# First feed-forward: norm factors folded into centred stage weights, normalised parts turned by DMAs

## The chip, the cores and the metric

The kernel runs on one core of one Trainium2 chip. The metric is the device time in microseconds of one execution, the median over the runs. A profiled execution lasts a little longer than its span, the time from the first recorded instruction to the last. Engines: TensorE (PE; its weight loads are PEld), VectorE (DVE), ScalarE (ACT), GpSimd (POOL), and SyncE (SP), which issues the DMAs here.

## The reference, cut to what matters

x has 4 batches of 512 tokens with 256 features. Layer 0 is attention with 16 heads, then the feed-forward that the change touches; layer 1 is attention and a gated feed-forward. Each half is entered by a layer norm with a scale and shift per batch, and left by a gated addition to x. The first feed-forward, on the modulated x:

```python
amp = jax.nn.sigmoid(x @ amp_w + amp_b)
ph = jnp.tanh(x @ ph_w + ph_b) * math.pi
h = (jnp.cos(ph) + jnp.sin(ph)) * amp
for l in range(2):
    e = h @ ent_w[l] + ent_b[l]
    ent = e @ ent_pw[l] + ent_pb[l]
    h = _layer_norm(h + ent, ln3_g[l], ln3_b[l])
    t = jnp.einsum('bsd,pdf->pbsf', h, path_w[l]) + path_b[l][:, None, None, :]
    mod = jnp.cos(phase[l]) + jnp.sin(phase[l])
    interf = jnp.sum(t * mod[:, None, None, :], axis=0)
    h = _layer_norm(h + interf, ln4_g[l], ln4_b[l])
```

## The kernel before

Every large product is done in fp16 with operands split in two parts, hi and lo: a_hi b_hi + a_hi b_lo + a_lo b_hi (`split3`, line 99). Between the norms the feed-forward is linear, so each of its four stages is one 256x256 weight (identity + ent_w ent_pw, or identity + the sum of the path weights times their phase factors) and one bias row. A unit is one stage of one batch; there are 16, in the order of `kk = 4 * stage + batch`.

The block starts behind the attention. In it:

- *Projections.* `ln1` normalises and modulates two batches at a time (lines 270 to 326). `z(b)` multiplies batch b with the amplitude and phase weights (24 matmuls of 512 columns), and ScalarE writes sigmoid and tanh (line 1381). TensorE's order is `ent_product(0)`, the transposes of batches 0 and 1, z(0), the other transposes, z(1) to z(3), `ent_product(1)`. `ent_product` (lines 1485 and 1488) is ent_w ent_pw in fp32 into bank 4, and a bias row from 8 matmuls with one column into bank 5.
- *Stage weights.* VectorE multiplies the path weights by the phase factors (lines 1614 and 1617), then `stage_weight` builds a weight (copy or sum, identity, row, lo part; lines 1627 to 1648); ScalarE writes the hi part (line 1387). ScalarE's order is z_act(0), hi parts of the norm, weight_hi(0), z_act(1), weight_hi(1), z_act(2), and so on. The fourth weight comes behind the sine.
- *Sine.* VectorE brings the angle into range (lines 1663 and 1665), ScalarE loads the sine table and takes the sine, VectorE multiplies by the amplitude (line 1671), ScalarE writes `hT_hi` (line 1403), GpSimd `hT_lo` (line 1331). GpSimd does `gg`, `gate` and `x` (lines 1316 to 1326) before that.
- *Units.* `product` on TensorE does four tiles of 128 tokens, each of six matmuls and two with one row for the bias (line 1524), into two of six banks. VectorE takes statistics from PSUM (line 1686, then the six small operations of lines 341 to 349), GpSimd the power -0.5 and the mean times it (lines 1337 and 1339), ScalarE writes the normalised tile in fp32 (line 1418), TensorE turns it with eight transposes into banks 6 and 7 (line 1542), in the middle of the product two units on. VectorE applies gain and shift on the way out of PSUM (line 1705), ScalarE writes hi (line 1429), GpSimd and VectorE lo (lines 1348 and 1710). So 12 of 16 units are turned; the last four are gated and added to x (lines 1247 and 1255). A loop of three units in three slots holds this order (`units`).
- *What follows.* `ln2` normalises batches 0 and 1 for layer 1 as soon as x is there (line 270 on, VectorE), then VectorE writes `wq_lo` (line 1726), and TensorE starts `projections(0)`.

SP's queue in this block holds loads only; the weight load `wq1` waits until all stage weights are ready. In the attention SP issues one DMA transpose per query tile (line 662), of 256 to 1024 columns in fp16: `parts` of 128x2w becomes `turned`.

## Time and profile before

| | us |
|---|---|
| median of 3 runs | 1014.81 (1009.68 to 1014.92) |
| profiled execution | 1012.59 |
| its span | 1010.8 |
| mean granted TensorE clock | 0.964 |
| TensorE busy | 918.7 (91%) |
| VectorE busy | 793.3 (78%) |
| GpSimd busy | 684.5 (68%) |
| ScalarE busy | 599.6 (59%) |

Busy time counts an engine's instructions over the whole span, so it is an average over the attention, which ends near 609 us, the first feed-forward (to about 782) and layer 1. The granted clock is a share of full speed. In the groups of instructions, the time behind the bar is the idle time of the engine ahead of them and what ended it.

### The profile page before, as it was taken

Reading aid. Unit: us, or ns where it says so; the run is one execution under the profiler, and the core shown is the slowest. Engines: PE = TensorE matmul, PEld = TensorE weight load, DVE = VectorE, ACT = ScalarE, POOL = GpSimd, SP = SyncE. Lnnn points to the kernel's source line nnn. Section 1 sums busy time; section 2 is a strip of 40 time slices with the busy share of each in tenths; the row PEclk is TensorE's granted clock in tenths of the full one; section 3 lists DMA queues with packets and bytes.
Section 4 is the critical chain, followed back from the end, with each engine's and each line's share of the span. In section 5 each row is a group of like instructions: output and inputs, shape, how many; then the busy total and the mean of one; then the engine's idle time right before and its main releaser. Section 6 shows DMA issues by size and latency. Waiting matters only on the chain. (4 is left out here: it accounts for less than half of the span.)

```text
span 1010.8 us, 18009 instructions
## 1 busy us (share of the span) xinstructions
PE 918.7 (91%) x5617; PEld 541.4 (54%) x5617; DVE 793.3 (78%) x1846; ACT 599.6 (59%) x1367; POOL 684.5 (68%) x815
## 2 busy tenths in 40 slices
PE   7989999999999999999999957688994979969998
PEld 4655555556555566555555534355662545634555
DVE  6878999988889988888887878997889945583222
ACT  4788777787777777677776733354454444424221
POOL 2678888989888899888987842894545523555231
PEclk9999999999999999999999978898996999979999
DMA  9546564344444344434446433001000000000001
GB/s 349 147 119 139 136 143 84 67 74 79 80 79 79 75 74 80 70 71 78 79 96 143 74 60 146 0 1 69 0 0 1 1 1 1 0 21 1 22 21 42
DMA packets 180852, 70.78 MB, mean 70 GB/s; under 512 B 173315, under 2 KB 173477, under 8 KB 179750
## 3 DMA queue, kind: packets, MB, share of 16 engines
q1 hardware_dynamic: 180774, 69.83, 31.0%
q8 instruction: 38, 0.62, 0.2%
q14 instruction: 40, 0.33, 0.1%
HBM read 25.74 MB, written 2.11 MB: 28 GB/s over the span
## 5 line engine op out<-in xcount | busy, mean ns | idle before, releaser
L713 POOL TENSOR_TENSOR parts<-prob,parts 128x512 f16<-128x512 f32 (+3 forms) x256 | 247.5, 986 | 15.0 <-ACT parts L779 5.0
L707 POOL TENSOR_SCALAR prob<-prob,sinv 128x512 f32<-128x512 f32 (+3 forms) x256 | 158.5, 619 | 76.5 <-DVE sinv L968 58.0
L788 ACT ACTIVATE prob<-prob,smin 128x512 f32<-128x512 f32 (+3 forms) x256 | 140.5, 550 | 54.1 <-DVE smin L959 54.1
L779 ACT ACTIVATE parts<-prob 128x512 f16<-128x512 f32 (+3 forms) x256 | 120.1, 469 | 59.9 <-POOL prob L707 47.4
L959 DVE CUSTOM_DVE_ANT_0 prob<-bank,alibi 128x512 f32<-128x512 f32 (+3 forms) x256 | 111.2, 487 | 15.6 <-PE bank L99 10.2
L1156 PE MATMUL bank<-turned,v_hi 128*128 128x128 f16 (+3 forms) x512 | 104.0, 303 | 10.9 <-DMA turned<-parts 10.8
L99 PE MATMUL bank<-hT_hi,wqk_hi 128*128 128x512 f16 x256 | 97.8, 382 | 0.4 <-DVE hT_lo L500 0.2
L99 PE MATMUL bank<-hT_lo,wqk_hi 128*128 128x512 f16 x256 | 97.6, 381 | 0.0
L99 PE MATMUL bank<-hT_hi,wqk_lo 128*128 128x512 f16 x256 | 97.5, 381 | 0.0
L888 DVE SCALAR_TENSOR_TENSOR q_lo<-bank,bcol,q_hi 128x512 f16<-128x512 f32 x64 | 47.9, 748 | 48.4 <-ACT q_hi L756 48.1
L929 DVE TENSOR_SCALAR onehot<-idx,entry,lutb 128x1072 f16<-128x1072 f16 x120 | 82.5, 729 | 0.1
L1141 PE MATMUL bank<-wo_hi,ctx_hi 128*128 128x256 f16 x256 | 70.5, 275 | 9.1 <-DVE ctx_lo L964 5.4
L1156 PE MATMUL bank<-turned,v_lo 128*128 128x128 f16 (+3 forms) x256 | 77.7, 304 | 0.0
L99 PE MATMUL bank<-k_hi,q_hi 128*128 128x512 f16 (+3 forms) x256 | 73.8, 301 | 4.3 <-DVE q_lo L888 3.9
L99 PE MATMUL bank<-k_lo,q_hi 128*128 128x512 f16 (+3 forms) x256 | 76.9, 300 | 0.0
L99 PE MATMUL bank<-k_hi,q_lo 128*128 128x512 f16 (+3 forms) x256 | 73.5, 300 | 0.0
L1141 PE MATMUL bank<-wo_hi,ctx_lo 128*128 128x256 f16 x256 | 70.6, 276 | 0.0
L1141 PE MATMUL bank<-wo_lo,ctx_hi 128*128 128x256 f16 x256 | 70.5, 275 | 0.0
L693 POOL TENSOR_TENSOR alibi<-dist,slopes 128x512 f32<-128x512 f32 x64 | 66.3, 1037 | 0.1
L771 ACT ACTIVATE ctx_hi<-bank,bcol 128x512 f16<-128x512 f32 x64 | 43.7, 683 | 33.7 <-PE bank L1156 32.9
L1950 POOL TENSOR_TENSOR mT_lo<-prod,mT_hi 128x512 f32 (+3 forms) x24 | 27.8, 1157 | 50.8 <-ACT mT_hi L1971 50.8
L1156 PEld LDWEIGHTS bank<-turned,v_hi 128*128 128x128 f16 x512 | 45.7, 99 | 28.3 <-DMA turned<-parts 16.2
(263 smaller groups left out, 2500.0 us busy)
## 6 DMA issues: line engine op xcount, KB each, us to landing
stage<-in_wqk SPq DMA_DIRECT2D x8, 512.0 KB, 4.1
turned<-parts SPq DMA_TRANSPOSE x256, 2.9
idx<-in_idx SPq DMA_DIRECT2D x1, 2144.0 KB, 14.1
stage<-in_wv SPq DMA_DIRECT2D x4, 512.0 KB, 6.1
stage<-in_wo SPq DMA_DIRECT2D x4, 512.0 KB, 4.1
gate<-gate_rows SPq DMA_DIRECT2D x4, 512.0 KB, 5.2
entwT<-in_entwT SPq DMA_DIRECT2D x2, 1024.0 KB, 7.4
entpw<-in_entpw SPq DMA_DIRECT2D x2, 1024.0 KB, 9.7
```

What stands on the lines that cost most here:

```text
L99: ins = pe.matmul(out, a, b, start=(i == 0), stop=(i == len(terms) - 1), **kw)
L693: g.tensor_tensor(alibi[slot][:], dist[:], slopes[:, ds(head, 1)].broadcast_to([P, S]), ALU.mult).then_inc(s_alibi, 1)
L707: g.tensor_scalar(part, part, sinv[:, t:t + 1], PS, ALU.mult, ALU.mult).then_inc(s_norm, 1)
L713: g.tensor_tensor(prob_part(1, t), prob[:, SOFF[t]:SOFF[t] + (t + 1) * P], prob_part(0, t), ALU.subtract).then_inc(s_plo0, 1)
L771: act.activation(ctx_hi[:], ctx_bank[:, :], ACT.Identity, bias=bcol[:, ds(2 * H + out_h, 1)]).then_inc(s_chi, 1)
L779: act.activation(prob_part(0, t), prob[:, SOFF[t]:SOFF[t] + (t + 1) * P], ACT.Copy).then_inc(s_phi0, 1)
L788: act.activation(part, part, ACT.Exp, bias=smin[:, t:t + 1], scale=-1.0, accum_out=ssum[:, t:t + 1]).then_inc(s_exp, 1)
L888: v.scalar_tensor_tensor(q_lo[:], q_bank[:, :], bcol[:, ds(head, 1)], q_hi[:], ALU.add, ALU.subtract).then_inc(s_qlo, 1)
L929: v.tensor_scalar(out, idx16[:, r * DCHUNK:(r + 1) * DCHUNK], entry[:, ds(m, 1)], lutb[:, 1 + part, ds(m, 1)], ALU.is_equal, ALU.mult).the ...
L959: v.tensor_tensor_reduce(prob[:, SOFF[t]:SOFF[t] + w], score_out[t], alibi[r % 2][:, S - w:S], 1.0 / (WS * WS), 3e38, ALU.add, ALU.min, sm ...
L1141: ins = pe.matmul(oa[t // 2][:, (t % 2) * D:(t % 2 + 1) * D], ch[:, t * P:(t + 1) * P], wh[:, out_h, :], start=(out_first and t % 2 == 0 a ...
L1156: ins = pe.matmul(ctx_bank[:, j * P:512], vp[:, slot, j, col:col + HD], turned_part(part, j), start=(j == 3 and i == 0), stop=(j == 0 and ...
```

## The change

- *Weights.* TensorE now builds the whole stage weight in PSUM: `stage_w(i)` adds the identity by a matmul, and for the path stages multiplies both path weights by `ident2` (sqrt(2) times the identity). ScalarE copies it out and sums its rows (`accum_out`), subtracts the mean over the outputs (a centred weight gives products with mean zero), and writes the hi part scaled by the gain of the norm ahead of it; VectorE does the mean and the lo part. `stage_row(i)` makes the bias row, with the shift of the norm ahead times the weight, and it is centred too (`bias_row`). GpSimd multiplies path weights and bias rows by the phase factors.
- *Angle.* VectorE's two operations a batch go; ScalarE takes abs(tanh - 0.25) behind each z_act, and the sine's own scale and bias do the rest. `hT_lo` is written by GpSimd (first half of the features) and VectorE (second).
- *Units.* No mean and no gain or shift is left, so the normalised tile is the PSUM tile times one factor a token. ScalarE writes `xn_hi`, VectorE `xn_lo`, both fp16 straight from PSUM, and SP turns each with one DMA transpose of 128x1024 into `fT_hi` and `fT_lo`. TensorE does products only, each batch in its own two banks, from code written out for the 16 units. Statistics have three small operations instead of six. Each engine goes through the units in order.
- *Order.* TensorE: z(1), stage_w(1), stage_row(0), z(2), stage_w(2), stage_row(1), z(3), stage_w(3), stage_row(2), stage_row(3). ScalarE: weight(0), z_act(1), weight(1), bias_row(0), z_act(2), weight(2), bias_row(1), z_act(3), weight(3), bias_row(2), bias_row(3), sine table. GpSimd: path products, sine `hT_lo`, `gg` and `gate`, then per unit the power and, in the first eight, two additions to x. VectorE: statistics(u), then low(u-1), or in the last stage gated(u-1). `wq1` and two more loads are issued behind unit 3's transposes.

The diff, cut to its core (removed lines are mostly left out):

```diff
@@ -1168,32 +1168,42 @@
...
+    hq = [b2w(f"hq{i}", [P, KT, S], F32) for i in range(2)]
+    xn_hi = [b2w(f"xn_hi{i}", [P, TB, D], F16) for i in range(2)]
+    xn_lo = [b2w(f"xn_lo{i}", [P, TB, D], F16) for i in range(2)]
+    assert b2w.pos[0] <= EXTRA
+    b2x = layout(EXTRA)
+    fT_hi = b2x("fT_hi", [P, B, TB, KT, P], F16)
+    fT_lo = b2x("fT_lo", [P, B, TB, KT, P], F16)
+    assert b2x.pos[0] <= WO
...
+            def turn(u):
+                st, b = stage_of(u)
+                for src, dst, sem in ((xn_hi, fT_hi, s_xh), (xn_lo, fT_lo, s_xl)):
+                    sp.wait_ge(sem, TB * u + TB)
+                    sp.dma_start_transpose(dst[:, b, :, :, :].rearrange("p t c q -> p (t c) q"),
+                                           src[u % 2][:].rearrange("p t d -> p (t d)")).then_inc(s_fT[b], 16)
+            sp.wait_ge(s_rlo, 4)
+            sp.wait_ge(s_wlo2, 4 * KT)
+            for u in range(B):
+                turn(u)
             sp.dma_start(wq1[:], A["wqkv1"]).then_inc(s_wq1, 16)
             sp.dma_start(wo1[:], A["wout1"]).then_inc(s_wq1, 16)
             sp.dma_start(boutb[:], bass.AP(tensor=A["rows"].tensor, offset=R_BOUT * D, ap=[[0, P], [1, D]])
                          ).then_inc(s_bout, 16)
+            for u in range(B, 3 * B):
+                turn(u)
             sp.wait_ge(s_xb, NT)
...
 
         @block.gpsimd
         def _(g):
...
+            g.wait_ge(s_path, 32)
+            g.wait_ge(s_ph, 4)
+            g.tensor_tensor(brows[0:1, LE:, :], brows[0:1, LE:, :], turnm[0:1, :, :], ALU.mult).then_inc(s_pathm, 1)
+            for l in range(LE):
+                for p_ in range(PWN):
+                    pw = path[:, l, p_, :, :]
+                    g.tensor_tensor(pw, pw, turnm[:, l * PWN + p_, :].unsqueeze(1).broadcast_to([P, KT, D]), ALU.mult
+                                    ).then_inc(s_pathm, 1)
+            for b in range(B):
+                g.wait_ge(s_hhi, KT * b + 1)
+                g.tensor_tensor(hT_lo[:, 0, b * S:(b + 1) * S], sigm[:, 0, b * S:(b + 1) * S],
+                                hT_hi[:, 0, b * S:(b + 1) * S], ALU.subtract).then_inc(s_hlo, 1)
             g.wait_ge(s_gate2, 16)
...
+            for u in range(NU):
+                st, b = stage_of(u)
+                tiles = slice(b * TB, (b + 1) * TB)
+                g.wait_ge(s_ve, u + 1)
                 g.tensor_tensor(rstd[:, tiles], vareps[:, tiles], mhalf[:, tiles], ALU.pow).then_inc(s_rs, 1)
...
+                if st < 3:
+                    for i in range(2 * u, min(2 * u + 2, NT)):
+                        xt = x[:, i, :]
+                        g.tensor_tensor(xt, xt, gate[:, i // TB * D:(i // TB + 1) * D], ALU.add).then_inc(s_xb, 1)
+            ln2.gpsimd(g, 0)
...
+                act.activation(th, th, ACT.Abs, bias=quarter[:, 1:2]).then_inc(s_wrap, 1)
+            def weight(i):
+                w, ps = wst[i % 2], w_bank(i)
+                act.wait_ge(s_wmm, i + 1)
...
+                for c in range(KT):
+                    act.activation(w[:, c, :], ps[:, c * D:(c + 1) * D], ACT.Copy, accum_out=wsum[:, i, c:c + 1]
+                                   ).then_inc(s_wf, 1)
+                act.wait_ge(s_wmean, i + 1)
+                for c in range(KT):
+                    act.activation(w[:, c, :], w[:, c, :], ACT.Identity, bias=wmean[:, i, c:c + 1]).then_inc(s_wc, 1)
+                for c in range(KT):
+                    act.wait_ge(s_wc, KT * i + c + 1)
+                    gain = WS if i == 0 else gcols[:, gain_col(i) + c:gain_col(i) + c + 1]
+                    act.activation(wst_hi[:, i, c, :], w[:, c, :], ACT.Copy, scale=gain).then_inc(s_whi2, 1)
+            def bias_row(i):
+                ps = w_bank(i)[0:1, 0:D]
+                act.wait_ge(s_rmm, i + 1)
+                if i:
+                    act.wait_ge(s_rlo, i)
+                act.activation(wrow[:], ps, ACT.Copy, accum_out=rsum[:, i:i + 1]).then_inc(s_rf, 1)
+                act.wait_ge(s_rmean, i + 1)
+                act.activation(wrow[:], wrow[:], ACT.Identity, bias=rmean[:, i:i + 1]).then_inc(s_rc, 1)
+                act.wait_ge(s_rc, i + 1)
+                act.activation(brow_hi[:, i, :], wrow[:], ACT.Copy, scale=WS).then_inc(s_rhi, 1)
...
+            for u in range(3 * B):
+                st, b = stage_of(u)
+                act.wait_ge(s_rs, u + 1)
+                if u > 1:
+                    before = u - 2
+                    act.wait_ge(s_fT[before % B], 32 * (before // B + 1))
...
+                    act.activation(xn_hi[u % 2][:, t, :], stage_bank(b, t), ACT.Copy, scale=rstd[:, i:i + 1]
+                                   ).then_inc(s_xh, 1)
...
+            def stage_w(i):
+                l = i // 2
+                ps = w_bank(i)
...
+                if i % 2 == 0:
+                    pe.wait_ge(s_ent[l], 32)
+                else:
+                    pe.wait_ge(s_pathm, 1 + PWN * (l + 1))
+                    pe.wait_ge(s_gcols, 3)
+                for c in range(KT):
+                    out = ps[:, c * D:(c + 1) * D]
+                    if i % 2 == 0:
+                        for kc in range(EC):
+                            pe.matmul(out, entwT[l][:, kc, c * P:(c + 1) * P], entpw[l][:, kc, :], start=(kc == 0),
+                                      stop=False, skip_group_check=True)
+                    else:
+                        for p_ in range(PWN):
+                            pe.matmul(out, ident2[:, :], path[:, l, p_, c, :], start=(p_ == 0), stop=False,
+                                      skip_group_check=True)
+                    ins = pe.matmul(out[:, c * P:(c + 1) * P], ident[:, :], ident[:, :], start=False, stop=True,
+                                    skip_group_check=True)
                 ins.then_inc(s_wmm, 1)
...
+            def stage_row(i):
+                l = i // 2
+                out = w_bank(i)[0:1, 0:D]
+                pe.wait_ge(s_wc, KT * (i + 1))
+                terms = []
+                if i % 2 == 0:
+                    terms += [(cols[:, C_ENTB + l * EC + kc:C_ENTB + l * EC + kc + 1], entpw[l][:, kc, :])
+                              for kc in range(EC)]
+                    terms.append((ident[0:1, 0:1], brows[0:1, l, :]))
+                else:
+                    terms += [(ident2[0:1, 0:1], brows[0:1, LE + l * PWN + p_, :]) for p_ in range(PWN)]
+                if i:
+                    shift = C_LN + LN_OF[i] + LE * KT
+                    terms += [(cols[:, shift + c:shift + c + 1], wst[i % 2][:, c, :]) for c in range(KT)]
+                for n, (a, w) in enumerate(terms):
+                    ins = pe.matmul(out, a, w, start=(n == 0), stop=(n == len(terms) - 1))
+                ins.then_inc(s_rmm, 1)
+            stage_w(0)
             ln1.tensor(pe, 0)
             pe.wait_ge(s_alo, 1)
             z(0)
             ln1.tensor(pe, 1)
...
+            z(1)
+            stage_w(1)
+            pe.wait_ge(s_path, 32)
+            stage_row(0)
+            z(2)
+            stage_w(2)
+            stage_row(1)
+            z(3)
+            stage_w(3)
+            stage_row(2)
+            stage_row(3)
             pe.wait_ge(s_act2, 4 + 4 * B)
...
+            for u in range(NU):
+                st, b = stage_of(u)
+                if st == 0:
+                    pe.wait_ge(s_hlo, b + 1)
+                    pe.wait_ge(s_hlo1, b + 1)
+                    if b == 0:
+                        pe.wait_ge(s_wlo2, 4 * KT)
+                        pe.wait_ge(s_rlo, 4)
+                else:
+                    pe.wait_ge(s_fT[b], 32 * st)
...
+            def statistics(u):
+                st, b = stage_of(u)
+                tiles = slice(b * TB, (b + 1) * TB)
+                done = (TB + 2) * u
                 for t in range(TB):
...
+                    v.wait_ge(s_mm, TB * u + 2 * (t // 2) + 2)
+                    v.bn_stats(stats[:, b * TB + t, :], stage_bank(b, t)).then_inc(s_st, 1)
+                v.wait_ge(s_st, done + TB)
+                m2, dd = half_var[:, 0, tiles], half_var[:, 1, tiles]
+                v.scalar_tensor_tensor(m2, stats[:, tiles, 2], D * EPS * WS * WS, stats[:, tiles, 5], ALU.add, ALU.add
+                                       ).then_inc(s_st, 1)
+                v.tensor_tensor(dd, stats[:, tiles, 1], stats[:, tiles, 1], ALU.mult).then_inc(s_st, 1)
+                v.wait_ge(s_st, done + TB + 2)
+                v.scalar_tensor_tensor(vareps[:, tiles], m2, 1.0 / D, dd, ALU.mult, ALU.add).then_inc(s_ve, 1)
+            def low(u):
+                st, b = stage_of(u)
+                for t in range(TB):
+                    i = b * TB + t
+                    v.wait_ge(s_xh, TB * u + 2 * (t // 2) + 2)
+                    v.scalar_tensor_tensor(xn_lo[u % 2][:, t, :], stage_bank(b, t), rstd[:, i:i + 1],
+                                           xn_hi[u % 2][:, t, :], ALU.mult, ALU.subtract).then_inc(s_xl, 1)
+            def gated(u):
+                b = u % B
+                v.wait_ge(s_rs, u + 1)
+                for t in range(TB):
+                    i = b * TB + t
+                    v.scalar_tensor_tensor(xnq[b % 2][:, t, :], stage_bank(b, t), rstd[:, i:i + 1], gg[:, b, :],
+                                           ALU.mult, ALU.mult).then_inc(s_xm, 1)
+                if b < 2:
+                    v.wait_ge(s_xm, TB * b + TB)
+                    xb = x[:, b * TB:(b + 1) * TB, :]
+                    v.tensor_tensor(xb, xb, xnq[b % 2][:], ALU.add).then_inc(s_xb2, 1)
...
```

## Rows read from the trace of the kernel before

**Rows 1.** Windows: busy us of each engine (instructions), TensorE clock, DMA share, GB/s.

```profile
643.10:650.70 7.60, 0.38 (x3) 0.03 (x1) 7.53 (x16) 1.37 (x3) 7.52 (x7) 0.77 0.00 0
650.70:675.80 25.10, 22.57 (x96) 12.40 (x97) 23.84 (x27) 14.78 (x21) 24.73 (x21) 0.93 0.00 1
687.40:691.30 3.90, 3.37 (x16) 1.53 (x16) 2.95 (x17) 1.93 (x4) 2.40 (x4) 0.59 0.88 326
691.30:764.20 72.90, 71.31 (x528) 45.04 (x528) 60.18 (x167) 39.00 (x78) 32.51 (x37) 0.98 0.01 5
764.20:782.30 18.10, 4.28 (x17) 3.04 (x16) 17.09 (x48) 7.15 (x14) 10.66 (x10) 0.57 0.00 1
```

**Rows 2.** Waits, 600 to 800 us: us in total, times, longest.

```profile
ACT wst_hi L1387 <- DVE wst L1643: 12.3, 3, 9.5
```

**Rows 3.** Timeline, TensorE in the units: start us, us, what.

```profile
710.76 0.28 PE L1524 MATMUL bank<-wst_hi,hT_hi 128*128 x1
714.00 1.09 PE L1542 MATMUL bank<-ident,xnq 128*128 128x128 f32 x8
714.93 0.27 PE L1524 MATMUL bank<-wst_hi,hT_hi 128*128 x1
```

**Rows 4.** Timeline, VectorE and TensorE behind the last product.

```profile
764.21 1.22 DVE L1247 TENSOR_TENSOR xnq<-xnq,gg 128x1024 f32<-128x1024 f32 x1
768.93 1.41 DVE L270 BATCH_NORM_STATS2 stats<-x 128x6 f32<-128x256 f32 x4 [0.16 <-issue]
782.33 0.61 PE L99 MATMUL bank<-hT_hi,wq_hi 128*128 128x512 f16 x1 [3.68 <-DVE wq_lo L1726]
```

**Rows 5.** Timeline, VectorE at the first modulation; idle time in brackets.

```profile
624.88 3.09 DVE L287 TENSOR_SCALAR hq<-bank,modT 128x512 f32<-128x512 f32 x4 [2.56 <-PE bank L326]
```

**Rows 6.** Timeline, TensorE in the second `ent_product`.

```profile
662.66 7.07 PE L1485 MATMUL bank<-entpw,entwT 128*128 128x256 f32 x32
669.66 3.61 PE L1488 MATMUL bank<-entpw,cols 128*1 128x256 f32 x16
```

**Rows 7.** Single lines, GpSimd: ns min/median/max, starts; last, timeline, VectorE.

```profile
L1316 POOL TENSOR_TENSOR gg<-gate,rows x4: 900/1576/1589, 642.4 to 647.0; 128x256 f32<-128x256 f32 x4
L1320 POOL TENSOR_TENSOR gate<-gate,rows x4: 724/1170/1506, 648.0 to 651.3; 128x256 f32<-128x256 f32 x4
L1776 POOL TENSOR_TENSOR gbo<-gate,boutb x4: 725/727/729, 822.7 to 824.7; 128x256 f32<-128x256 f32 x4
L1255 POOL TENSOR_TENSOR x<-x,xnq x2: 2798/3032/3265, 784.4 to 787.7; 128x1024 f32<-128x1024 f32 x2
L1331 POOL TENSOR_TENSOR hT_lo<-sigm,hT_hi x8: 1152/1597/2137, 672.4 to 684.7; - x8
L1348 POOL TENSOR_TENSOR hT_lo<-hq,hT_hi x12: 1152/1156/1190, 695.0 to 758.1; 128x512 f32 x12
L1337 POOL TENSOR_TENSOR rstd<-vareps,mhalf x16: 1007/1455/1853, 688.0 to 768.8; 128x4 f32<-128x4 f32 x16
646.42 0.93 DVE L1617 SCALAR_TENSOR_TENSOR brows<-turnm,brows 1x256 f32<-1x256 f32 x1
```

**Rows 8.** Timeline, ScalarE; last, line 1671: ns min/median/max, first and last start.

```profile
663.57 1.28 ACT L1393 ACT_TABLE_LOAD   x1
664.86 2.03 ACT L1397 ACTIVATE tanh<-tanh 128x1024 f32<-128x1024 f32 x2
699.34 1.93 ACT L1418 ACTIVATE xnq<-bank,nmr,rstd 128x256 f32<-128x256 f32 x4 [3.89 <-POOL nmr L1339]
L1671 DVE SCALAR_TENSOR_TENSOR sigm<-tanh,sigm x8: 677/1210/1641, 666.1 to 680.3; - x6, 128x512 f32<-128x512 f32 x2
```

**Rows 9.** DMA transposes: one of 1024 columns, then all 256 of them.

```profile
L662 SPq DMA_TRANSPOSE turned<-parts x1: 1232/1232/1232, 592.9 to 592.9; - x1
DMA to landing us min/median/max: 3.2/3.2/3.2
...
DMA to landing us min/median/max: 2.3/2.9/7.7
```

More of the change, by code:

```diff
@@ L1508, in product @@
                 for t in range(TB):
[L1509 to L1512 removed]
                     tok = b * S + t * P
[L1514 removed]
                     terms = []
                     for c in range(KT):
[L1517 to L1519 removed]
+                        if st == 0:
+                            hh, hl = hT_hi[:, c, tok:tok + P], hT_lo[:, c, tok:tok + P]
+                        else:
+                            hh, hl = fT_hi[:, b, t, c, :], fT_lo[:, b, t, c, :]
@@ L1547, in last @@
-            def last():
-                product(NU - 2, (NU - 2) % NSL)
-                product(NU - 1, (NU - 1) % NSL)
-                ln2.tensor(pe, 0)
-            units(pe, first, body, last)
+            ln2.tensor(pe, 0)
             def projections(b):
@@ L1728, in _, with sine_lo @@
-            units(v, first, body, last)
+            def sine_lo(b):
+                v.wait_ge(s_hhi, KT * b + 2)
+                v.tensor_tensor(hT_lo[:, 1, b * S:(b + 1) * S], sigm[:, 1, b * S:(b + 1) * S],
+                                hT_hi[:, 1, b * S:(b + 1) * S], ALU.subtract).then_inc(s_hlo1, 1)
+            for b in range(B):
+                sine_times(b)
+                if b:
+                    sine_lo(b - 1)
+            sine_lo(B - 1)
+            def statistics(u):
+                st, b = stage_of(u)
+                tiles = slice(b * TB, (b + 1) * TB)
+                done = (TB + 2) * u
+                for t in range(TB):
+                    v.wait_ge(s_mm, TB * u + 2 * (t // 2) + 2)
[7 more added lines that the diff above has]
+                v.scalar_tensor_tensor(vareps[:, tiles], m2, 1.0 / D, dd, ALU.mult, ALU.add).then_inc(s_ve, 1)
@@ new lines, in _ @@
+            statistics(0)
+            for u in range(1, NU):
+                statistics(u)
+                if u - 1 < 3 * B:
+                    if u > 2:
+                        before = u - 3
+                        v.wait_ge(s_fT[before % B], 32 * (before // B + 1))
+                    low(u - 1)
+                else:
+                    if u - 1 == 3 * B:
+                        v.wait_ge(s_gg, B)
+                        v.wait_ge(s_xb, NT)
+                    if (u - 1) % B > 1:
+                        v.wait_ge(s_xb2, (u - 1) % B - 1)
+                    gated(u - 1)
```

392 lines of the change are left out of this document (119 added, 273 removed).

## The prediction

> **What bounds the kernel now.** I read the page's time slices first: TensorE is at 9 or more in most slices, and the hollow part lies around 600 to 820 us, where the feed-forward that the diff touches runs. The windows cut that part by stage [rows 1]. From the end of the second projection, z(1), at 643.1 TensorE does almost nothing until 650.7; the waits name what holds it, indirectly: ScalarE stood 9.5 us ahead of its first `wst_hi`, until VectorE had built the stage weight [rows 2], and the activations of z(1) are queued behind that. Then come projections, the weight products and the sine (to 675.8), two stage products (8.6 us), some 3 us of idling until 687.4, a restart at a granted clock of 0.59 (between the level of 1.2 GHz and that of 2.4), and fourteen products from 687.4 to 764.2, in which TensorE is busy 71.3 of the last 72.9 us. So that stretch is bounded by TensorE, at full clock. One unit there is four tiles of 1.08 us plus transposes of 0.93 us and a pause [rows 3]; measured, 76.8 us / 14 = 5.49 us a unit. After 764.2 comes a VectorE chain of 18.1 us up to the next projections [rows 1, 4]. What follows starts when those projections start, so I price the change by the moment at which they start.
>
> **The front, up to the first product.** First gain: today TensorE runs the bias-row product (8 fp32 matmuls) ahead of the first transposes, and VectorE waits 2.56 us for these [rows 5]. The row moves away, VectorE gets three small instructions (about 0.5): the chain up to z(1) is 2.0 earlier, so z(1) ends at 641.1.
>
> From there to the end of the last weight work TensorE now takes 30.2 us (643.1 to 673.3, where the second row product ends [rows 6]). What changes in it:
> - fp32 matmuls cost 7.07/16 = 0.44 us and 3.61/8 = 0.45 us each [rows 6]. Added: 8 path matmuls, 3.5 us; three pairs of identity matmuls of half the width, 1.3 us; bias rows with 9+4+11+4 = 28 matmuls where 8 were, 20 x 0.45 = 9.0 us.
> - The wait of 7.6 goes, another comes: stage_w(1) waits for `s_pathm` 3, with z(2) queued behind it. GpSimd is through with the `hT_lo` of the norm when its first `gg` starts, at 642.4 [rows 7], so then at 640.4; next it multiplies a row of 1x1024 and two tiles of 128x512. The latter cost 1.16 each [rows 7]. No one-partition product of GpSimd is in the trace; its bounds are 0 and 2.8 (128x1024, [rows 7]). I take 2.8, because the free length is the same. That gives 645.5, a wait of 4.4. The restart below full clock stays: it costs (1 - 0.93) x 25.1 = 1.8 us in one window and (1 - 0.59) x 3.9 = 1.6 in another [rows 1], so 1.7.
> Sum: 30.2 - 7.6 + 4.4 + 3.5 + 1.3 + 9.0 = 40.8, so TensorE ends its rows at 681.9. The weight work of ScalarE (six activations of 128x256 at 0.48 [rows 8] and VectorE's answer, about 3.3 us a weight) lies beside z(2), z(3) and the rows.
>
> Behind the last row comes a new chain, since the sine needs a new table: the last bias row on ScalarE and VectorE (three small activations, two answers; about 2.0, estimated from the same rows), the table load of 1.28, then sine(0), two `sine_times` pairs and `sine_lo(0)` on VectorE: 1.1 + 1.4 + 1.4 + 1.0 = 4.9 [rows 8]; with `sine_times` at its slowest of 1.64 a tile it would be 8.7. Product 0 starts at 681.9 + 2.0 + 1.3 + 4.9 = 690.1, against 675.8 now: +14.3. VectorE's wrapping of the angle and its path products lie beside TensorE's work today; what they held up is in the 7.6 above. `Abs` on ScalarE (1.0 each, as a sine) hides behind TensorE; without that cover, the last one would add 1.0.
>
> **The units.** Sixteen products of 4 x 1.08 = 4.32 [rows 3] are 69.1 us; the transposes, 12 x (0.93 + pause), are gone from TensorE. Does the chain of a unit fit into three other products (12.96 us)? After a product ends at T: two `bn_stats` of 0.35 [rows 4] and three small operations to T + 1.25, power on GpSimd (1.01 at least, [rows 7]) to 2.5, four ScalarE writes in 1.93 [rows 8] to 4.5; `low` waits in VectorE's order for the next statistics (T + 5.6) and ends at T + 7.2 (four passes over 256 columns of PSUM, priced like `bn_stats`); the DMA lands 3.2 later [rows 9], since the 1024-column transposes of the attention have this shape. T + 10.5: 2.4 us to spare, so units run at TensorE's pace, if nothing else holds them. VectorE has 3.3 us of work a unit, GpSimd 3.5 in the first eight (a power and two additions), ScalarE 1.93: all under 4.32. SP's two transposes (1.2 us each to issue) are under it too; the weight loads moved behind unit 3's transposes delay unit 4's by about 2 at most, and that is inside its slack.
>
> The exception is unit 0. GpSimd is in order, and the diff puts the four sine `hT_lo` ahead of the four `gg` and four `gate` products, and these ahead of the first power. The sine part ends on GpSimd 9.8 after its start (four sines and eight copies on ScalarE): 685.2 + 9.8 = 695.0. The eight products have bounds 0.73 (undisturbed, L1776) and 1.58 (beside VectorE) [rows 7]; I take 0.8, because VectorE then runs mostly statistics from PSUM, and GpSimd's `hT_lo` beside such work stayed at 1.16, while beside the sine's it rose to 2.1 [rows 7]. So 6.4, and 1.15 for the power: 702.6. Then 1.93 + 0.9 + 0.6 + 3.2 = 6.6 to landing: product 4 at 709.2, where TensorE is free at 707.4. A wait of 1.8.
>
> [...]
>
> Last product ends at 690.1 + 69.1 + 1.8 = 761.0, against 764.2.
>
> **The tail.** Now VectorE has a backlog at 764.2 (the gate product and sum of batch 1, 2.4 us), then statistics, normalisation, modulation, `wq_lo` [rows 4]. After: statistics 1.25, gating of unit 14 and unit 15 (1.6 each), then the same chain from 768.9 on (13.4): 17.9 against 18.1. No change; 1 either way. The two gate products behind `wq_lo` hide behind TensorE's projections, so removing them gives nothing.
>
> Sum: (690.1 - 675.8) + (69.1 + 1.8) - 88.4 - 0.2 = -3.4 us. From the profiled execution's 1012.59 (span 1010.8) that is 1009.2; the median of three, 1014.81, is 2.2 above it, which would give 1011.4. I predict 1010.5.
>
> **A rule against the change.** A transpose of 1024 columns through the DMA is complete in 3.2 us here [rows 9], eight 128x128 blocks in one, while TensorE needs 0.93 for eight blocks in fp32 [rows 3]; the DMA's time is off TensorE, and blocks overlap in it. The Trainium skill, "VectorE: DVE Perf Modes", section "Rules for kernel authors", advises TensorE for a 128x128 transpose when PSUM will do, and its section "The three transpose paths" lists 1.3 us a block for the DMA; sixteen in turn would be 21 us a unit, an estimate from that page, which the 3.2 us for eight contradicts.
>
> **Rivals.**
> - *GpSimd decides late (slower side).* Place: the eight products ahead of the first power. At the contended lengths (4 x 1.58 + 4 x 1.5 = 12.3, power up to 1.85) the power ends at 709.2, product 4 starts at 715.8, TensorE idles 8.4 and restarts at half clock (1.7): last product 769.3, with the tail +4.9, 1017.5 from 1012.6. It decides from the point where the products exceed about 1.2 each. For: medians of 1.17 to 1.58 [rows 7]. Against: what VectorE does then.
> - *The front is shorter.* If the one-partition product costs nothing, TensorE waits 1.6 instead of 4.4 (2.8 less), keeps its clock (1.7), and the gain is 3.4 + 4.5 = 7.9: 1004.7. For: it has one partition of data. Against: VectorE's 1x256 product took 0.93 [rows 7], not less than its operations of 256 columns on 128 partitions (0.35 to 0.4).
> - *The transposes pace the units.* If they land in 7.7 us, the slowest of the trace [rows 9], a batch comes round every T + 15.0 + 4.32, 4.83 a unit, 12 x 0.51 = 6 us more: +2.7, 1015. For: two every 4.3 us, with weight loads between them once. Against: in the attention four are issued back to back, and the median landing is still 2.9 [rows 9].
> - *Transposes one block at a time.* If the shortest landing, 2.3 us for its two blocks of 128 [rows 9], were the price of blocks in turn, 1.15 each, sixteen would take 18.4 a unit and twelve units 169 more: about 1180. Against: 3.2 for eight. That is what the rule above would bring.
>
> **Chances.** Forecast (gain between 0 and 5) 0.40; GpSimd late 0.22; shorter front 0.23; transposes pace 0.13; blocks one at a time 0.02. About 0.5%, 5 us, is what a measurement tells from no change. Part of the late and the pacing cases stays within it: faster 0.30, within 0.48, slower 0.22. The range for 8 in 10 is 1003 to 1018; the likeliest case's own range is 1007 to 1014.
>
> **What would show it.** Right: no transposes of TensorE between the stage products, tiles at 1.08 us without pause from product 4 on, first product near 690, last ending near 761, one pause of 1 to 3 us ahead of product 4 released by a DMA, GpSimd's power of unit 0 near 702, landings near 3.2. Wrong: units above 4.4 us each (pacing), a pause over 6 us with GpSimd's products above 1.2 (late), rows ending well before 680 (front), or a tail that differs from 18 us by over 2.

## The result, and the profile after

The changed kernel takes 1022.97 us (median of 16 runs, 1015.68 to 1032.21), the kernel before 1014.87 (16 runs, 1009.04 to 1018.32). The ratio is 1.008, with a 95% interval of 1.0049 to 1.0111: slower by 0.8%, where I had forecast 1010.5 and a range up to 1018. (The ratios, here and below, leave out executions over 1.5% above the fastest of their kernel: here the one of 1032.21.) The profiled execution of the changed kernel took 1016.11 us (span 1014.3), near the fastest of its sixteen; against the profiled execution of before (1012.59) that is +3.5. So there are two things to explain: +3.5 where I had -3.4, and a median that lies 7 us above the profiled execution, with a spread of 16 us where the kernel before has 9.

The block begins (first product of the entity weights) at 610.7 us in the trace of before and at 608.9 in that of after, since the attention ahead of it was 1.9 shorter in that execution. Times "from the block's start" below are counted from there. The block, up to the first projection of layer 1, takes 175.6 us against 171.6 before: +4.0, where the forecast had -3.4. So the +3.5 of the whole execution is these 4.0, less the 1.9 of the attention, and 1.3 more in the rest of layer 1 (229.8 against 228.5 us).

Windows of the changed kernel, cut at its stages (busy us of each engine with instructions, TensorE clock, DMA share, GB/s), to be held against [rows 1]:

```profile
619.80:624.79 4.99, 1.31 (x8) 0.87 (x9) 4.93 (x9) 4.20 (x6) 2.37 (x3) 0.82 0.08 31
624.79:629.80 5.01, 5.01 (x12) 1.73 (x13) 4.90 (x18) 0.69 (x1) 3.52 (x4) 0.50 0.00 0
640.35:644.40 4.05, 0.16 (x1) 0.00 (x0) 4.05 (x1) 3.18 (x5) 4.05 (x4) 0.89 0.00 0
644.40:650.00 5.60, 5.59 (x15) 3.96 (x16) 2.91 (x3) 0.84 (x4) 2.58 (x2) 0.50 0.00 0
682.60:691.30 8.70, 0.07 (x1) 0.00 (x0) 5.04 (x9) 8.06 (x13) 1.83 (x2) 0.61 0.00 0
691.30:695.00 3.70, 3.64 (x17) 1.72 (x18) 3.70 (x4) 2.18 (x3) 2.34 (x2) 0.54 0.00 0
695.00:709.50 14.50, 14.50 (x110) 8.38 (x110) 12.23 (x30) 4.37 (x10) 12.41 (x16) 1.00 0.14 11
711.90:716.90 5.00, 5.00 (x27) 2.57 (x28) 3.02 (x10) 3.14 (x8) 2.39 (x3) 0.67 0.84 160
716.90:766.20 49.30, 48.45 (x359) 27.29 (x357) 39.29 (x122) 14.54 (x35) 16.66 (x19) 1.00 0.65 133
766.20:784.50 18.30, 4.18 (x16) 3.04 (x16) 17.48 (x51) 2.52 (x4) 8.22 (x7) 0.60 0.00 0
```

Read the first number behind the comma (TensorE) with the clock column. In three windows TensorE is mostly idle (from 619.80, 640.35 and 682.60), and ahead of 711.89 there is a fourth pause, below. Each time the window behind it is full of work at a clock of 0.50 to 0.67 (0.50 is the lower of the two levels, 1.2 GHz). Busy time looks perfect there (5.01 of 5.01); only the clock tells that up to half of it is lost.

What TensorE waited for, on its timeline (start us, us, what, idle time and releaser in brackets):

```profile
624.79 0.58 PE L99 MATMUL bank<-hT_hi,amph_hi 128*128 128x512 f16 x1 [2.19 <-issue]
644.40 1.22 PE L1517 MATMUL bank<-path,ident 128*128 128x256 f32 x2 [3.90 <-POOL path L1334]
681.64 1.02 PE L1539 MATMUL bank<-wst,cols 128*1 128x256 f32 x4
691.36 0.37 PE L1581 MATMUL bank<-wst_hi,hT_hi 128*128 128x256 f16 x1 [8.69 <-issue]
711.89 0.40 PE L1581 MATMUL bank<-wst_hi,fT_hi 128*128 128x256 f16 x1 [1.73 <-DMA fT_lo<-xn_lo]
731.51 0.28 PE L1581 MATMUL bank<-wst_hi,fT_hi 128*128 128x256 f16 x1 [0.79 <-DMA fT_lo<-xn_lo]
```

And GpSimd and ScalarE between the last bias row and unit 0's scaled copy, which is the chain ahead of product 4 (answers to [rows 7, 8]); the first line is GpSimd's product on one partition, which belongs to the wait at 644.40:

```profile
639.57 2.34 POOL L1330 TENSOR_TENSOR brows<-brows,turnm 1x1024 f32<-1x1024 f32 x1
688.69 1.31 POOL L1338 TENSOR_TENSOR hT_lo<-sigm,hT_hi 128x512 f16<-128x512 f32 x1 [41.71 <-ACT hT_hi L1445]
697.66 3.23 POOL L1344 TENSOR_TENSOR gg<-gate,rows 128x256 f32<-128x256 f32 x4
700.96 2.78 POOL L1348 TENSOR_TENSOR gate<-gate,rows 128x256 f32<-128x256 f32 x4
703.82 1.01 POOL L1356 TENSOR_TENSOR rstd<-vareps,mhalf 128x4 f32<-128x4 f32 x1
...
684.61 1.28 ACT L1435 ACT_TABLE_LOAD   x1
704.86 1.57 ACT L1461 ACTIVATE xn_hi<-bank,rstd 128x256 f16<-128x256 f32 x4 [8.12 <-POOL rstd L1356]
```

The releaser "issue" at 691.36 names nobody; that the bias row, the table load and the sines stood between is read from ScalarE's order. The 41.71 us in brackets are GpSimd's idle time, all of it ahead of its first sine difference.

Landings of the turned low parts (us, min/median/max), to be held against [rows 9]:

```profile
DMA to landing us min/median/max: 3.1/3.2/6.5
```

### The profile page after: what moved, and what is told of

It reads as the page before. It is cut to its first block and busy times, and to the rows that moved or that the text cites. A ratio compares the mean times of both kernels' runs of the same rounds, so it can differ in the third digit from the quotient of the medians.

```text
span 1014.3 us, 17118 instructions
## 1 busy us (share of the span) xinstructions
PE 919.0 (91%) x5577; PEld 537.0 (53%) x5577; DVE 758.4 (75%) x1799; ACT 591.8 (58%) x1375; POOL 649.4 (64%) x790
```

## The experiments

My theory (A in the texts) was that the time goes into pauses of TensorE and the half clock behind them; its rivals were the pace of the turning DMAs, GpSimd's order, and a spread that comes from outside the block. In the texts below, e_load is run 3, e_warmgp run 5, e_front run 8 and e_lazy run 9. The cuts of code are shortened; `...` and the comments in them are mine.

**1. The changed kernel again, unedited.**

> The changed kernel once more, unedited, profiled. Its sixteen times spread from 1015.7 to 1032.2 us while the one execution read so far took 1016.1, so most of the loss of the median has not been seen in a trace. Theory A (pauses of TensorE and the half clock behind them): the instructions before and after each pause take the same time as in the first trace, and a longer execution shows more or longer stretches at the half clock, in or right behind the pauses ahead of the first modulation's first product, of stage product 0 and of stage product 4; 5 us of extra time would be about 5 us x 2 = 10 us of TensorE's work at half clock. Theory B (the turning DMAs pace the units): the extra time lies in stage units 4 to 11, whose landings take longer than 3.2 us and whose products wait for them, more than the 6 us of waits on a turned part seen so far. Theory C (spread by something outside the changed stretch): the block's first 150 us are as long as in the first trace and the extra time lies before or behind.

It took 1018.77 us. The pause ahead of product 0 is again 8.69 us, to the hundredth. Windows from product 0 on:

```profile
694.30:712.30 18.00, 18.00 (x80) 8.27 (x80) 12.32 (x25) 5.06 (x10) 13.27 (x16) 0.53 0.08 15
712.30:771.50 59.20, 58.65 (x434) 33.07 (x432) 47.14 (x146) 19.08 (x47) 22.67 (x27) 1.00 0.65 132
```

Eighteen us at the half clock behind the same pause that cost 3.7 us of it in the first trace. The stretch is full of work both times. It cost less in the end than the 8.5 us it takes from TensorE (last product 158.8 us from the block's start, 157.3 in the first), because the slow products 0 to 3 cover the wait ahead of product 4. Theory B falls here: in the second window everything runs at one unit per 4.3 us. What the traces show of two executions, the mean granted clocks show of all sixteen: the seven of up to 1020.90 us had 0.954 to 0.959, the nine from 1022.88 us on 0.939 to 0.947.

**2. GpSimd's gate products first.** The loops of `gg` and `gate` stand ahead of the four sine differences:

```
+            for b in range(B):   # gg, then gate, moved up
+                g.tensor_tensor(gg[:, b, :], ...)
             for b in range(B):
                 g.wait_ge(s_hhi, KT * b + 1)
```

> Only GpSimd's order is changed: its eight products of 1x... the gates with the last norm's factors (6.0 us in all) run before its four differences of the sine's low part instead of behind them, in the 41.7 us in which GpSimd has nothing to do. Theory A/C' (GpSimd's line sets product 4): the power of unit 0 comes 5 to 6 us earlier (698 to 699 in place of 703.8), ScalarE's first scaled copy no longer waits 8 us for it, the 1.7 us pause ahead of stage product 4 and the 1.7 us that its half clock costs go: 3 to 3.5 us faster than the changed kernel in the same clock, about 1012.5 against 1016 and, if that half clock is what makes the spread, more than that in the median. Rival (the first landing of the turning DMAs, at about 5 us, sets product 4): ScalarE starts earlier but the product still waits; gain under 1 us. Rival (products 0 to 3 themselves hide it): product 4 can't start before product 3 ends, gain at most the 1.7 us pause.

Median 1017.57 us (12 runs, 1010.21 to 1030.69), ratio to before 1.0036 [1.0008, 1.0065]: 5.4 less than the changed kernel's median. The power of unit 0 ends 91.5 us behind the block's start, 4.4 earlier than in the first trace, and no pause is left ahead of product 4; but the products ahead of it run at the half clock in this trace, which would hide such a pause too. The runs fall into two groups, seven from 1010.2 to 1018.4 and five from 1022.5 to 1030.7. The profiled one belongs to the second, and its windows from product 0 say why:

```profile
691.60:721.60 30.00, 30.00 (x126) 13.53 (x126) 16.36 (x38) 8.05 (x17) 10.92 (x12) 0.50 0.23 45
721.60:774.90 53.30, 52.55 (x388) 29.51 (x386) 42.67 (x132) 16.11 (x39) 19.06 (x22) 1.00 0.62 127
```

Thirty us at the half clock, again behind a pause of 8.69. The 1012.5 expected "in the same clock" can't be read from this execution.

**3. The weight loads ahead of the first turning DMAs.**

```
             sp.wait_ge(s_wlo2, 4 * KT)
+            sp.dma_start(wq1[:], ...); sp.dma_start(wo1[:], ...); sp.dma_start(boutb[:], ...)
             for u in range(B):
                 turn(u)
```

> Only SyncE's order is changed: the loads of the second attention's weights (wq1, wo1, boutb) are issued before the first four units' turning DMAs instead of behind them. Theory A: the pause of 0.8 us at 731.5 and ScalarE's 5.5 us wait for a turned low part go, worth 0.8 to 1.5 us in all; about 1015 against 1016. Theory B (the turning DMAs pace the units and anything beside them costs): the loads lie in a stretch with idle queues, so units 4 to 7 land 1 to 3 us sooner and the gain is 2 to 4 us. Rival: the loads (1 MB) are still moving when unit 0's parts are issued and product 4 waits longer than its 1.7 us: slower by 1 to 3 us.

A miss: 1029.75 us (6 runs, 1018.92 to 1034.02), ratio 1.0143 [1.0102, 1.0184]. Windows:

```profile
691.60:735.40 43.80, 43.77 (x183) 19.60 (x184) 23.94 (x60) 11.22 (x25) 21.71 (x26) 0.50 0.25 48
735.40:780.20 44.80, 44.69 (x331) 25.21 (x330) 35.87 (x111) 12.94 (x31) 14.26 (x16) 1.00 0.54 107
```

No product waits for a DMA in that stretch; 43.8 us at 0.50 are 21.9 us lost. Whether the loads cost anything by themselves is asked again in run 6.

**4. TensorE kept busy in two pauses.** 20 identity products ahead of the first modulation's and 38 ahead of stage product 0:

```
+            for _ in range(38):
+                pe.matmul(bank[7][:, 0:P], ident[:, :], ident[:, :], start=True, stop=True)
```

> Idle work alone is added: 20 extra 128x128 float32 products of the identity on TensorE ahead of the first modulation's first product (it idled 5 us there) and 38 ahead of stage product 0 (it idled 8.7 us there), about 0.21 us each at full clock; their results are overwritten. Theory A (restarts at the half clock): the first product's 5 us at the half clock (2.5 us lost) and those behind 691 (1.7 us lost) run at full clock and nothing else moves, so 4 us faster than the changed kernel, 1012 against 1016, if the extra products end before what they cover; where they end late, up to 3 us of that is given back. If the clock's restarts make the spread of the sixteen times, the spread becomes narrower than 16 us too. Rival (the clock follows the chip's power or load and not the pauses): granted clock unchanged in those stretches, time the same or up to 4 us longer by the added work.

Median 1020.11 us (12 runs, 1012.74 to 1028.87), ratio 1.0053 [1.0025, 1.0082]; 2.9 less than the changed kernel's median, which the intervals don't tell from nothing, and a spread still of 16: 4 and a narrower spread had been expected. The two stretches aimed at are at full clock, but the pause ahead of product 4 stayed (2.55 us), and behind that one the clock now fell:

```profile
693.80:711.00 17.20, 17.20 (x129) 9.79 (x128) 15.00 (x29) 6.27 (x13) 14.46 (x17) 1.00 0.05 10
713.70:720.70 7.00, 7.00 (x30) 3.18 (x30) 3.70 (x12) 3.13 (x8) 2.92 (x4) 0.51 0.96 137
```

**5. Both together** (12 and 38 identity products, and GpSimd's order of run 2).

> Both pauses of TensorE are covered together: 12 extra identity products ahead of the first modulation, 38 ahead of stage product 0 (as before), and GpSimd's eight gate products moved ahead of its sine differences, so that product 4 follows product 3 without a pause. Theory A (a pause drops TensorE to the half clock, and how long it stays there differs from execution to execution: 3.6 us behind product 0 in the first trace, 18, 30 and 45 us in the three after it): with no pause the granted clock is 1.0 from stage product 0 to 15, product 0 starts at about 79.5 to 81.5 us behind the block's start, product 15 ends 70.5 us behind product 0's start (16 units of 4.3 to 4.4), 151 to 152 in all against 157.3 to 169.7 in the traces so far; the median falls to 1009 to 1012, and the spread of the times narrows to that of the kernel before (9 us). Rival (the spread is of the kernel's transfers or of the attention ahead): median falls by 4 to 5 us from 1020 at most, spread stays 16 us.

Median 1010.53 us (7 runs, 1005.64 to 1010.90), ratio 0.995 [0.9935, 0.9966]. The spread is 5 us. The trace is of the fastest of the seven; in it product 0 starts at 78.0 us and product 15 ends at 147.2. From product 0 to the end of product 15:

```profile
688.90:758.20 69.30, 69.18 (x513) 39.18 (x512) 59.42 (x171) 24.25 (x56) 30.10 (x34) 1.00 0.61 117
```

16 x 4.33 us at a clock of 1.00 and nothing else. This is the run that shows where the loss of the median was: the work of the change is all in it, and extra work besides, and it is 12.4 us faster than the changed kernel (the ratios to before, 1.008 and 0.995, are clearly apart). How the 12.4 divide is less sure. By the medians GpSimd's order is worth 5.4 of them (run 2 against the changed kernel) and the covered pauses 7.0 (this run against run 2), but the intervals of the changed kernel overlap with those of run 2 and of run 4; run 4 shows that the covered pauses alone don't give the 7.0 as long as the pause ahead of product 4 is left.

**6. Run 5 with the loads of run 3.**

> e_warmgp with the one edit of e_load: the loads of the second attention's weights issued ahead of the first four units' turning DMAs. e_load alone gave 1029.8 us against the changed kernel's 1023, where 1015 had been expected, and its trace shows TensorE at the half clock from 691.6 to 735. Theory A (the longer time is the half clock behind the same 8.7 us pause, an accident of that kernel's executions and not the loads): with the pauses covered the loads' place is worth nothing, median 1009 to 1011.5 as e_warmgp's 1010.5, clock 1.0 from product 0 to 15. Rival (the loads ahead of the first turning pairs really delay the units): product 4 waits, median 1013 or more.

Median 1009.70 us (12 runs, 1006.46 to 1011.50), ratio 0.9964 [0.9948, 0.9981]. From product 0 to the end of product 15, in an execution of 1011.45 us:

```profile
693.70:762.90 69.20, 69.15 (x513) 39.15 (x512) 59.31 (x170) 24.22 (x56) 30.08 (x34) 1.00 0.56 100
```

So the loads ahead of the first turning DMAs cost nothing once TensorE has no pause ahead of product 0, and what run 3's trace lost was half clock. Why five of that kernel's six executions took over 1025 us (mean granted clock 0.939 to 0.946) is open: that the place of the loads has no part in how long the half clock lasts isn't shown, since run 3's one edit went with the longest of all.

**7. The kernel before, with its one pause among the first stage products covered** (13 identity products behind stage product 1).

> The kernel before, with one edit: 13 extra identity products on TensorE behind stage product 1, in the 2.9 us in which it waited for GpSimd's low part and behind which it ran at the half clock from 688.2 to about 695. Theory A (every pause near 3 us costs a restart at the half clock in this kernel too, though a short one): the products of unit 2 run at full clock, 2 to 3.5 us faster than before, 1011 against 1014.3. Rival (the half clock is peculiar to the changed kernel's longer pauses; before loses nothing in the median): within 1 us of before, or slower by what the extra products overrun, at most 1 us.

Median 1014.52 us (12 runs), ratio 1.0006 [0.9994, 1.0019]: the rival held, and no gain shows in the median. With unit 2 at full clock (1.00 from 685 to 690 and on), TensorE's next transposes waited longer for ScalarE, 1.57 us where it was 0.59:

```profile
694.85 1.09 PE L1544 MATMUL bank<-ident,xnq 128*128 128x128 f32 x8 [1.57 <-ACT xnq L1418]
```

That takes back a part only: from product 2 to the end of product 15 this trace has 75.3 us against 76.9 before, 1.6 less. One trace of each can't say more, as single executions differ by more than that; the interval leaves room for a gain of 0.6 us.

**8. Another order of the front.** All four modulations first on TensorE, then stage weights and bias rows (in banks of their own); sine table loaded behind the last sigmoid; GpSimd as in run 2; no extra products.

```
             z(1)
-            stage_w(1)
-            stage_row(0)
             z(2)
-            stage_w(2)
...
             z(3)
+            stage_w(1); stage_w(2); stage_w(3)
+            for i in range(4): stage_row(i)
```

> The order of the part ahead of stage product 0 is changed, and GpSimd's gate products are moved as in the run beside it; no extra products. TensorE does the four modulations' first products in a row and the three other stage weights and the four bias rows behind them (in banks of their own); ScalarE loads the sine table behind the last sigmoid pair and puts weights, sines, differences and bias rows in turns; VectorE follows. Theory A with the chain of the front (bias rows, table, sines, one behind the other: 82.5 us to product 0): product 0 starts at 67 to 72 us, 10 to 14 us earlier, and the pause ahead of it is shorter than 8.7 us but not gone, so half-clock stretches of unequal length stay: median 1004 to 1010 and a spread of over 9 us. Rival (VectorE's normalising of the first LayerNorm's later blocks and ScalarE's own work bound the front, and not the order): product 0 within 4 us of 82.5, median 1012 to 1018.

Median 1011.45 us (12 runs, 1009.60 to 1019.05), ratio 0.9979 [0.9957, 1.0001]. Product 0 starts at 75.8 us, 6.7 earlier than in the changed kernel, not the 10 to 14 that I expected: it waits for all four bias rows, though the first sines were through at 664.7 and GpSimd's first difference at 669.4. The median is in neither range, and the interval still holds "no change" from the kernel before.

```profile
687.87 0.37 PE L1580 MATMUL bank<-wst_hi,hT_hi 128*128 128x256 f16 x1 [7.42 <-DVE brow_lo L1655]
```

Half clock from 687.9 to 702.3 (14.4 us at 0.50).

**9. Product 0 waits for its own stage alone.** The rows of stages 2 and 3 are made behind product 1; the turning DMAs wait for their data only. GpSimd's order of run 2 and 12 identity products ahead of the first modulation are in it too.

```
-                    if b == 0:
-                        pe.wait_ge(s_wlo2, 4 * KT)
-                        pe.wait_ge(s_rlo, 4)
+                if b == 0:   # at every stage
+                    pe.wait_ge(s_wlo2, KT * (st + 1))
+                    pe.wait_ge(s_rlo, st + 1)
```

> The order of the front goes further than in e_front: stage product 0 waits only for the weight and bias row of its own stage; the bias rows of stages 2 and 3 are made behind stage product 1, in banks that units 0 to 2 don't use; sines, weights and rows take turns on ScalarE; the turning DMAs of units 0 to 3 wait for their own data alone; 12 extra identity products ahead of the first modulation, none ahead of product 0, which now follows TensorE's last stage weight. Theory A (chain of the front and pauses with half clock): in e_front product 0 waited from 680.4 to 687.9 for the last of four bias rows though the first sine was done at 663.6; here it starts at 60 to 64 us behind the block's start (78.0 in e_warmgp, 75.8 in e_front), at full clock, the units follow without a pause or with one of at most 3 us at product 2 (two bias rows ahead of it), product 15 ends at 134 to 138, against 147.2 in e_warmgp: median 998 to 1002, spread under 9 us. Rival (ScalarE is the bound once the order is free: its weights, sines, rows and first scaled copies add to over 20 us behind 657): product 0 at 62 but product 4 waits 5 us or more and restarts at the half clock; median 1004 to 1010.

Median 1004.54 us (9 runs, 999.37 to 1011.76), ratio 0.9917 [0.9886, 0.9948]. Product 0 at 63.8, no pause to product 4: that much as expected. But the last product ended at 149.1, not 138, and the spread is 12 us, not under 9. One pause is left, ahead of product 8, since unit 4's turned low part came late behind the 1.15 MB of weight loads (the text of run 10 calls it unit 5's). TensorE had been busy at full clock for 41.5 us up to that pause; the clock fell 0.9 us after work had begun again:

```profile
675.00:716.50 41.50, 41.50 (x288) 21.64 (x285) 31.68 (x91) 19.65 (x50) 19.53 (x24) 1.00 0.47 92
716.25 0.27 PE L1594 MATMUL bank<-brow_lo,ones 1*128 1x256 f16 x1
718.03 0.28 PE L1594 MATMUL bank<-wst_hi,fT_hi 128*128 128x256 f16 x1 [1.52 <-DMA fT_lo<-xn_lo]
718.79 0.29 PE L1594 MATMUL bank<-brow_hi,ones 1*128 1x256 f16 x1
718.91 0.38 PE L1594 MATMUL bank<-brow_lo,ones 1*128 1x256 f16 x1
719.23 0.39 PE L1594 MATMUL bank<-wst_hi,fT_hi 128*128 128x256 f16 x1
...
719.00:736.20 17.20, 17.20 (x74) 7.70 (x72) 8.69 (x26) 4.79 (x13) 3.28 (x4) 0.51 0.41 80
DMA to landing us min/median/max: 3.1/3.2/7.2
```

A pause of 1.52 us is followed by 17.2 us at 0.51, which is 8.4 us lost.

**10. The loads in four parts**, one behind each turning pair of units 4 to 7.

```
             for u in range(B, 3 * B):
                 turn(u)
+                if u < 2 * B:
+                    dst, src = parts[u - B]
+                    sp.dma_start(dst, src).then_inc(s_wq1, 16)
```

> e_lazy with SyncE's loads of the second attention's weights cut into four parts of 256 KB, one behind each of the turning pairs of units 4 to 7, and the 128 KB bias behind unit 11's, in place of 1.15 MB ahead of unit 4's pair. In e_lazy's trace the turned part of unit 5 came late by that and TensorE paused 1.52 us at 716.5, and then ran at the half clock from 719.2 to about 736 (half of 17 us lost: 8 us for a pause of 1.5). Theory A (a single short pause can cost a half-clock stretch of up to 45 us): no pause between product 0 and product 15, granted clock 1.0 throughout, product 15 ends 63.8 + 71 to 74 = 135 to 138 us behind the block's start (149 in e_lazy), median 996 to 1000, spread under 9 us. Rival (any load beside the turning DMAs delays a part long enough): pauses of under 1 us at two or more units, median within 2 us of e_lazy's 1004.5 and its spread of 12 us.

Median 999.67 us (6 runs, 996.40 to 1004.71), ratio 0.987 [0.9838, 0.9902]: 1.3% faster than the kernel before, 23 us faster than the changed one.

```profile
675.70:751.90 76.20, 76.09 (x544) 41.24 (x541) 60.69 (x180) 31.18 (x77) 29.01 (x34) 1.00 0.53 106
DMA to landing us min/median/max: 3.0/3.2/3.5
```

The last product ends at 140.0 instead of the 135 to 138 expected. Not a pause: the stretch holds the two bias rows, 7.0 us (684.3 to 691.3), and 16 units in 69.2, all 76.2 us busy at full clock.

The ten traces of the changed kernel and its variants also speak against the last rival, a spread from outside. From its start to the first projection of layer 1 the block took between 158.3 us (run 10) and 188.1 (run 3); everything else in those executions took 839.7 to 843.4 (841.0 in the kernel before).

## Why the prediction was wrong, step by step

The view behind the forecast was right: the work that the change adds and removes came out within a few us of the sum. What failed is the treatment of TensorE's clock.

| from the block's start | predicted | first trace of after |
|---|---|---|
| z(1) ends | 30.4 | 31.5 |
| wait ahead of the second stage weight | 4.4 | 4.05 |
| last bias row ends | 71.2 | 73.8 |
| product 0 starts | 79.4 | 82.5 |
| power of unit 0 ends | 91.9 | 95.9 |
| product 4 starts | 98.5 | 103.0 |
| last product ends | 150.3 | 157.3 |
| tail | 17.9 | 18.3 |

- *First gain of 2.0 (z(1) earlier)*: 0.9 came. z(0) did start 2.2 us earlier, as VectorE got its transposes sooner, but the row product that I moved away had filled TensorE's gap there. Now that gap is 2.19 us behind one of 1.96 (windows, 619.80), and the next 5.0 us ran at the half clock: 2.5 lost (z(0) ran at full clock before). I counted the gain on one engine and not what the freed time does on the other.
- *The wait ahead of the second stage weight*: right (one-partition product 2.34 us for 2.8 taken; the value 0 of "the front is shorter" is excluded). Its restart, taken at 1.7, was 2.8 in this trace (5.60 at 0.50), and 0 in run 5, where a pause of 3.44 us was followed by full clock.
- *Chain behind the last row*: 8.7 for 8.2. Right. But behind it I let product 0 start at full clock. I had priced the restart behind the 7.6 us pause at the front and in the rival "GpSimd decides late", not here, where my own sum made a pause of 8.2: the term stood at nothing, and by the traces it is 1.7 to 21.9 us.
- *GpSimd's products*: 6.0 for 6.4 (0.81 and 0.70 each). "GpSimd decides late" is wrong in its condition. Yet the order that it named did cost: the pause of 1.73 us that I forecast as 1.8 was priced as a pause alone, and a half-clock stretch followed it (5.0 us at 0.67, 1.7 lost). Moving the products, where GpSimd had had 41.7 idle us, went with 5.4 us less in the median, with the reserve made at run 5.
- *The units*: 4.32 us, as forecast (TensorE 20.00 of 20.00 from 740 to 760). Landings 3.2, as forecast. "The transposes pace the units" is wrong; what came late was one landing of 6.5 behind the weight loads, 3.3 us where I had taken "about 2 at most" into a slack of 2.4: a pause of 0.79 ahead of product 8.
- *The tail*: right.

So the sum up to the last product is off by 7 us in the profiled execution, and the tail adds 0.4: about 2.6 at the end of the rows, 0.5 in the chain, 1.7 and 1.7 for two restarts behind product 0 and 4 (a part of the first also delays the power of unit 0), 0.8 for the loads. The rest of the median's loss, 7 us above that execution, is in the length of the half-clock stretch, which I took for a constant read off one trace. That is the step that failed: the price of a restart, "so 1.7", counted once at the front and put at nothing ahead of product 0 and of product 4. In its place the runs show 1.7 to 21.9 us behind the pause ahead of product 0 alone.

Even that one trace had more to say. My 1.6 came from a window that ends at 691.3, and the half clock of the kernel before went on to 695.0:

```profile
688.20:691.30 3.10, 2.57 (x11) 0.98 (x10) 2.18 (x12) 1.93 (x4) 2.17 (x4) 0.50 0.87 313
691.30:695.00 3.70, 3.63 (x16) 2.58 (x16) 1.80 (x3) 2.75 (x6) 0.03 (x1) 0.51 0.24 96
```

Half of these 6.8 us is 3.4, twice what I priced. With 3.4 each for the two restarts that the forecast left out, an estimate from this trace, its 1009.2 would have been 1016.0 for the profiled execution, which took 1016.11. That is partly luck, as the list above has other errors; and it doesn't give the median, for which a stretch of no fixed length is needed.

What the change itself is worth with that taken out, run 5 shows: 1010.53 against 1014.31, a gain of 3.8 us in the medians (5.1 by the ratio, between 3.4 and 6.6) where my sum had 3.4. They are not quite the same thing, since run 5 also leaves out the 1.8 us wait. Against the forecast's number, 1010.5, it proves nothing about the kernel as it stands: the time is that of a kernel with these pauses.

Why the kernel before doesn't suffer: for its pause at unit 2, run 7 shows that another engine is late anyway and takes a part of the loss on itself. For the other pauses the same is argued, not shown. In the changed kernel TensorE alone bounds the sixteen products, so that half-clock time behind product 4 counts in full: run 9 lost 8.4 us to it and 1.5 to the pause, and its last product ends 9.1 later than that of run 10, which has neither. The profile of before showed a clock of 0.59 and 0.93 in [rows 1]; I read these as prices and not as a sign of a state that can last.

## What to carry to other kernels

When TensorE becomes the sole bound of a stretch, look first at the pauses ahead of and in it: one of 1.5 us can cost many times its length, so a wait that looks hidden "but for 1.8 us" should be removed or filled with idle products, if they end before what they cover. Move independent work of an in-order engine (here eight gate products, and weight loads on SyncE) to where that engine has nothing to do, and let a product wait for its own stage's operands only. A time whose executions spread more than those of the kernel beside it needs a second and a third trace before its loss is explained.

## What the runs showed of the hardware

- The half clock behind a pause has no fixed length. Behind the same pause of 8.69 us ahead of the same product it lasted 3.7, 18.0, 30.0 and 43.8 us in four traces (TensorE busy all the time, clock 0.50 to 0.54), in executions of about 1016, 1019, 1023 and 1030 us. The first two are the same kernel, unedited. What ends it is open; no run varied that alone.
- Nor does a pause always bring it. The second stage weight's products started behind 3.44 us of idling at full clock in run 5 and behind 3.89 us at the half clock in run 6 (four products of 128x256 in 1.13 and in 2.07 us):

```profile
644.90 1.13 PE L1517 MATMUL bank<-path,ident 128*128 128x256 f32 x4 [3.44 <-POOL path L1334]
```

```profile
646.85 2.07 PE L1517 MATMUL bank<-path,ident 128*128 128x256 f32 x4 [3.89 <-POOL path L1334]
```

- The fall can come after work has begun again, 0.9 us after in run 9, where the pause was 1.52 us and the 41.5 us ahead of it were full.
- GpSimd's product on one partition, 1x1024, took 2.34 us: nearly the time of 128x1024 in [rows 7] (2.80 to 3.27).
